# Softmax denominators inverted once as 128x32 and spread through memory, in a new order of steps

### What does this kernel compute?

```python
def _L0_attn_ref(x, w_qkv, w_out):               # x: 16 x 256 x 128, 16 heads of 8
    q, k, v = split_heads(x @ w_qkv)
    attn = softmax(einsum('bhnd,bhmd->bhnm', q, k) / sqrt(128), axis=-1)
    out = einsum('bhnm,bhmd->bhnd', attn, v)
    return merge_heads(out) @ w_out
def _L0_ffn_ref(x, ...):                         # router, top 2 of 8 experts, and a shared one
    ...
x = x + layernorm(attn(layernorm(x)))
x = x + layernorm(ffn(layernorm(x)))
```

### What was edited?

The denominators are loaded once each, 16 heads times 256 as a 128x32 tile, and inverted in that form. The inverses go to memory (rden_spill) and come back as 128x256, each row read eight times (rden_load). Norm waits for this load and no longer for the reciprocal. Blocks 0 and 15 keep their way.

```diff
-        den = ring(2, "den", [P, N])
+        den = ring(2, "den", [P, 32])
+        inv = ring(2, "inv", [P, 32])
...
+        inv_dram = [nc.dram_tensor(f"inv_dram{r}", [P, 32], F32).ap() for r in range(2)]
...
-                    rows = pv_dram[b % 2].rearrange("g (m k) n -> (g m) k n", k=16)
-                    sp.dma_start(den[b % 2][:], rows[:, 8:16, :]).then_inc(den_loaded[b % 2], DMA)
+                    rows = pv_dram[b % 2].rearrange("g (m k) (a r) -> (g m) k a r", k=16, r=32)
+                    sp.dma_start(den[b % 2][:], rows[:, 8]).then_inc(den_loaded[b % 2], DMA)
+                if (b := due(tick, "rden_spill")) is not None:
+                    sp.wait_ge(recip_done, b + 1)
+                    if b >= 3:
+                        sp.wait_ge(inv_loaded[b % 2], landed1(1, b - 2))
+                    sp.dma_start(inv_dram[b % 2], inv[b % 2][:]).then_inc(inv_spilled[b % 2], DMA)
+                if (b := due(tick, "rden_load")) is not None:
+                    sp.wait_ge(inv_spilled[b % 2], landed1(1, b))
+                    if b == 2:
+                        sp.wait_ge(direct_norm_done, 1)
+                    if b >= 3:
+                        sp.wait_ge(norm_done, b - 2)
+                    src = inv_dram[b % 2].rearrange("(m k a) r -> m k (a r)", m=16, k=1).broadcast_to([16, 8, N])
+                    sp.dma_start(rden[b % 2][:], src).then_inc(inv_loaded[b % 2], DMA)
...
-                        nc.vector.reciprocal(rden[b % 2][:], den[b % 2][:]).then_inc(recip_done, 1)
+                        nc.vector.reciprocal(inv[b % 2][:], den[b % 2][:]).then_inc(recip_done, 1)
...
-                    pool.wait_ge(recip_done, b + 1)
+                    pool.wait_ge(inv_loaded[b % 2], landed1(1, b))
```

The table TIMES is new as a whole, and most of the filler matmuls of blocks 1 to 5 are left out. Five of its lines:

```diff
-    "pv_copy": [764, 1048, 1420, 1784, 2180, 2608, 3036, 3624, 4052, 4504, 4872, 5336, 5876, 6212, 6644, 7096],
+    "pv_copy": [728, 1036, 1344, 1708, 2176, 2552, 3036, 3604, 3976, 4448, 4984, 5368, 5936, 6296, 6688, 7140],
-    "recip": [840, 1268, 1608, 1980, 2340, 2848, 3316, 3872, 4248, 4688, 5092, 5560, 6020, 6544, 6868, 7152],
+    "recip": [784, 1176, 1500, 1920, 2360, 2752, 3184, 3816, 4284, 4608, 5176, 5588, 6124, 6448, 6860, 7212],
+    "rden_load": [None, 1240, 1604, 2056, 2472, 2976, 3240, 3916, 4364, 4736, 5296, 5652, 6184, 6536, 6936, None],
-    "norm": [None, 1356, 1656, 2020, 2464, 2884, 3348, 3936, 4288, 4828, 5360, 5592, 6188, 6620, 6900, None],
+    "norm": [None, 1304, 1668, 2136, 2536, 3044, 3436, 3996, 4456, 4848, 5400, 5740, 6252, 6656, 6980, None],
-    "proj": [876, 1380, 1684, 2204, 2564, 3056, 3460, 3992, 4440, 4884, 5412, 5732, 6204, 6664, 6956, 7224],
+    "proj": [824, 1368, 1700, 2192, 2612, 3096, 3476, 4024, 4500, 4880, 5444, 5756, 6288, 6708, 7008, 7276],
...
-    "maxT": {0: 9, 2: 1}, "qk": {0: 2}, "s1_2": {0: 1, 1: 1}, "s1_3": {1: 1}, "s1_6": {2: 3, 3: 2}, "s2_3": {1: 4},
-    "s2_4": {0: 3}, "s2_5": {0: 4}, "sel1": {0: 3}, "xT": {0: 17, 3: 4, 5: 1},
+FILL = {"maxT": {0: 9}, "qk": {0: 2}, "s1_2": {0: 1}, "s2_4": {0: 3}, "s2_5": {0: 4}, "sel1": {0: 3}, "xT": {0: 17}}
```

More of the change, by code:

```diff
@@ L35 @@
 TIMES = {
[L36 to L68, removed]
[4 rows of a table removed]
-    "spill": [None, 296, 492, 572, 772, 1012, 1364, 1820, 2304, 2720, 3320, 3788, 4072, 4660, 5032, 5612],
-    "s1_2": [300, 488, 716, 988, 1276, 1672, 2144, 2520, 2936, 3448, 3892, 4408, 4836, 5272, 5748, 6196],
-    "qh_copy": [320],
[5 rows of a table removed]
-    "stack": [None, 368, 548, 707, 884, 1180, 1680, 1932, 2532, 3140, 3548, 3964, 4336, 4976, 5280, 5792],
[3 rows of a table removed]
@@ L85 @@
-    "load_minus": [404],
[3 rows of a table removed]
[L89 to L92, removed]
[11 rows of a table removed]
-    "load_wgu": [197],
[9 rows of a table removed]
-    "pv_copy": [764, 1048, 1420, 1784, 2180, 2608, 3036, 3624, 4052, 4504, 4872, 5336, 5876, 6212, 6644, 7096],
@@ L115 @@
-    "osel": [796, None, None, None, None, None, None, None, None, None, None, None, None, None, None, 7112],
-    "recip": [840, 1268, 1608, 1980, 2340, 2848, 3316, 3872, 4248, 4688, 5092, 5560, 6020, 6544, 6868, 7152],
-    "norml": [860, None, None, None, None, None, None, None, None, None, None, None, None, None, None, 7188],
-    "proj": [876, 1380, 1684, 2204, 2564, 3056, 3460, 3992, 4440, 4884, 5412, 5732, 6204, 6664, 6956, 7224],
-    "proj_copy": [888, 1400, 1764, 2220, 2604, 3120, 3500, 4004, 4456, 4908, 5432, 5784, 6220, 6684, 6980, 7240],
@@ L120 @@
-    "stats2": [904, 1436, 1840, 2256, 2664, 3136, 3512, 4064, 4508, 4924, 5496, 5880, 6232, 6696, 6988, 7248],
-    "load_bias": [198],
[10 rows of a table removed]
-    "pv_spill": [None, 1108, 1444, 1812, 2192, 2620, 3048, 3644, 4060, 4544, 4896, 5356, 5896, 6268, 6668, None],
-    "router": [1124, 1724, 2176, 2612, 3084, 3620, 4056, 4524, 4984, 5376, 5872, 6284, 6652, 6948, 7212, 7416],
-    "lg": [1136, 1736, 2208, 2676, 3100, 3636, 4076, 4572, 5004, 5404, 5888, 6300, 6672, 6960, 7228, 7428],
-    "den_load": [None, 1152, 1520, 1892, 2272, 2688, 3124, 3756, 4172, 4604, 4972, 5460, 5952, 6380, 6760, None],
@@ L136 @@
-    "gu0": [1156, 1756, 2216, 2696, 3108, 3660, 4104, 4596, 5020, 5420, 5912, 6320, 6688, 6972, 7236, 7436],
-    "pv_load": [None, 1164, 1576, 1900, 2268, 2796, 3260, 3712, 4152, 4612, 4960, 5472, 6016, 6316, 6792, None],
[3 rows of a table removed]
-    "rwz": [1204],
[4 rows of a table removed]
-    "top": [1308, 1832, 2616, 2972, 3576, 4032, 4492, 4988, 5388, 5736, 5980, 6496, 6700, 6996, 7257, 7433],
-    "ha1": [1340, 1940, 2376, 2772, 3276, 3792, 4228, 4732, 5132, 5588, 6008, 6444, 6764, 7044, 7294, 7496],
-    "hb1": [1352, 1964, 2384, 2828, 3304, 3820, 4244, 4744, 5148, 5604, 6012, 6456, 6776, 7052, 7300, 7508],
@@ L149 @@
-    "norm": [None, 1356, 1656, 2020, 2464, 2884, 3348, 3936, 4288, 4828, 5360, 5592, 6188, 6620, 6900, None],
[3 rows of a table removed]
-    "g_recip": [1428, 2296, 2784, 3180, 3596, 4108, 4576, 5060, 5492, 5836, 6152, 6488, 6904, 7028, 7258, 7477],
[4 rows of a table removed]
-    "weights": [1500, 2344, 2792, 3204, 3604, 4168, 4588, 5076, 5504, 5844, 6200, 6536, 6912, 7056, 7290, 7470],
[4 rows of a table removed]
-    "w_spill": [1552, 2388, 2852, 3248, 3668, 4208, 4648, 5156, 5548, 5940, 6260, 6592, 6932, 7080, 7380, None],
-    "tanh4": [1592, 2092, 2516, 2988, 3472, 3952, 4384, 4848, 5260, 5776, 6116, 6576, 6884, 7164, 7372, 7576],
@@ L165 @@
-    "w_load": [1612, 2448, 2900, 3296, 3736, 4252, 4724, 5200, 5584, 5984, 6280, 6640, 6992, 7128, 7400, None],
[6 rows of a table removed]
-    "down": [1804, 2636, 3156, 3532, 4020, 4476, 4948, 5468, 5812, 6252, 6572, 6880, 7160, 7260, 7572, 7612],
-    "down_copy": [1852, 2712, 3200, 3580, 4112, 4536, 4992, 5520, 5856, 6288, 6624, 6936, 7208, 7412, 7592, 7624],
[5 rows of a table removed]
-    "store": [2080, 3028, 3544, 3888, 4528, 4864, 5500, 5772, 6364, 6628, 6780, 7184, 7456, 7540, 7652, 7660],
-    "wsel": [7532],
-    "hwl0": [7588],
-    "hwl1": [7596],
@@ L183 @@
-    "hwl2": [7600],
-    "hwl3": [7604],
-}
-FILL = {
-    "maxT": {0: 9, 2: 1}, "qk": {0: 2}, "s1_2": {0: 1, 1: 1}, "s1_3": {1: 1}, "s1_6": {2: 3, 3: 2}, "s2_3": {1: 4},
-    "s2_4": {0: 3}, "s2_5": {0: 4}, "sel1": {0: 3}, "xT": {0: 17, 3: 4, 5: 1},
-}
+    "load_x": [0, 16, 8, 60, 64, 288, 396, 460, 716, 732, 1380, 1796, 1760, 2264, 2500, 3120],
+    "xT": [4, 140, 248, 316, 496, 780, 1012, 1484, 1820, 2456, 2900, 3356, 3844, 4360, 4852, 5268],
+    "lay0a": [12],
+    "load_wgu": [20],
+    "lay1": [24],
@@ new lines @@
+    "stats1": [28, 84, 104, 192, 208, 400, 448, 528, 1144, 1260, 1776, 2060, 2972, 3160, 3580, 4176],
+    "aggr1": [32, 92, 152, 220, 284, 404, 632, 940, 1196, 1756, 2048, 2700, 3152, 3332, 4116, 4200],
+    "lay0b": [36],
+    "rstd1": [40, 100, 156, 240, 368, 408, 664, 968, 1356, 1988, 2104, 2824, 3368, 3768, 4332, 4668],
+    "wqk": [44],
+    "wv": [48],
+    "minusm": [52],
+    "apply1": [56, 128, 232, 264, 480, 572, 756, 1420, 1724, 2040, 2468, 3056, 3424, 4080, 4548, 5104],
+    "qk": [68, 160, 268, 372, 524, 804, 1048, 1584, 2024, 2572, 3064, 3472, 3980, 4472, 4892, 5396],
@@ new lines @@
+    "xT_copy": [72, 148, 260, 328, 508, 792, 1028, 1508, 1856, 2540, 3012, 3376, 3864, 4384, 4876, 5356],
[9 rows of a table added]
+    "v_copy": [132, 224, 360, 472, 772, 980, 1396, 1748, 2288, 2744, 3256, 3692, 4224, 4672, 5148, 5712],
+    "va1": [136],
+    "sel3": [144],
+    "kh_copy": [164],
+    "ql_copy": [168],
+    "selq": [176],
+    "kl_copy": [180],
+    "rwz": [188],
+    "load_minus": [204],
[3 rows of a table added]
+    "spill": [None, 244, 352, 592, 744, 1056, 1440, 1828, 2304, 2732, 3416, 3700, 4172, 4676, 5068, 5660],
[3 rows of a table added]
+    "qh_copy": [276],
[4 rows of a table added]
@@ new lines @@
+    "stack": [None, 320, 436, 692, 832, 1244, 1620, 2076, 2588, 2928, 3508, 3944, 4376, 5008, 5320, 5884],
[3 rows of a table added]
+    "pickm": [348],
[3 rows of a table added]
```

(65 more changed lines are left out.)

### What did one profiled run look like?

The page is one execution under the profiler, slowest core; times in us unless marked ns, Lnnn a source line. Parts: engine busy times, 40 slices in busy tenths (PEclk is TensorE's granted clock), DMA queues, the critical chain, the costliest instruction groups (busy, mean ns, idle before and its releaser), DMA issues.

```text
span 368.8 us, 10013 instructions
## 1 busy us (share of the span) xinstructions
PE 350.2 (95%) x3288; PEld 227.3 (62%) x3288; DVE 317.2 (86%) x801; ACT 263.0 (71%) x501; POOL 199.2 (54%) x509
## 2 busy tenths in 40 slices
PE   8999999999999999999998999999999999997884
PEld 7856655544565556575757565656765556666674
DVE  8797688989999999999887999999999986664784
ACT  4752678689788868968876778778778878862230
POOL 7333052314664564768574464745773676757373
PEclk9999999999999999999999999999999999998999
DMA  2555866454665555355567554477365131422021
GB/s 84 139 146 133 201 182 116 132 116 130 159 179 101 161 144 134 113 116 157 132 185 165 152 120 127 129 169 175 85 178 141 29 117 39 111 63 72 4 72 43
DMA packets 59937, 45.63 MB, mean 124 GB/s; under 512 B 8983, under 2 KB 56983, under 8 KB 59887
## 3 DMA queue, kind: packets, MB, share of 16 engines
q1 hardware_dynamic: 59886, 45.00, 48.0%
HBM read 26.69 MB, written 17.81 MB: 121 GB/s over the span
## 4 chain that ended last, share of the span: by engine, by line
PE 53%; DVE 14%; issue 12%; POOL 10%; DMA 4%; ACT 3%; SPq 2%; POOLq 0%; DVEq 0%; ACTq 0%
PE pvp L688 10%; DVE mx L1080 7%; PE sc L672 6%; PE sc L656 6%; PE bank_d L847 5%; PE bank_d L873 5%; PE bank_d L695 4%; PE bank_d L848 4%; PE bank_a L741 3%; DMA den<-pv_dram 2%; DMA pv_dram<-pv_sb 2%; POOL rstd L1247 2%; POOL hidden L1333 2%; PE bank_d L815 1%; PE sc L637 1%
## 5 line engine op out<-in xcount | busy, mean ns | idle before, releaser
L1080 DVE TENSOR_REDUCE mx<-sc 128x4 f32<-128x1024 f32 x128 | 154.1, 1216 | 16.1 <-PE sc L656 15.3
L903 ACT ACTIVATE pr<-sc 128x1024 f32<-128x1024 f32 x128 | 130.7, 1024 | 24.5 <-PE sc L672 23.7
L688 PE MATMUL pvp<-pr,va 128*32 128x256 f32 x1024 | 68.5, 385 | 0.0
L847 PE MATMUL bank_d<-x3T,wg_sb 128*128 128x256 f32 x154 | 52.1, 420 | 1.6 <-DVE lg L1156 0.8
L672 PE MATMUL sc<-qs,ks 51*128 51x256 bf16 x512 | 49.7, 274 | 1.7 <-DMA qs<-mT 1.2
L656 PE MATMUL sc<-ks,qs 48*128 48x256 bf16 x512 | 49.6, 272 | 1.5 <-DVE mx L1080 1.1
L1333 POOL TENSOR_TENSOR hidden<-hidden,rwb 128x256 f32<-128x256 f32 x60 | 42.5, 734 | 12.2 <-DMA rwb<-rw_dram 12.1
L848 PE MATMUL bank_d<-x3T,wu_sb 128*128 128x256 f32 x154 | 45.8, 379 | 0.0
L688 PEld LDWEIGHTS pvp<-pr,va 128*32 128x32 f32 x1024 | 26.7, 109 | 25.1 <-issue 12.4
L1247 POOL TENSOR_TENSOR rstd<-vareps,mhalf 128x2 f32<-128x2 f32 x60 | 41.9, 698 | 0.0
L986 ACT ACTIVATE th<-bank_d 128x256 f32<-128x256 f32 x77 | 29.4, 382 | 15.3 <-PE bank_d L848 14.4
(11 more groups left out here) (145 smaller groups left out, 530.0 us busy)
## 6 DMA issues: line engine op xcount, KB each, us to landing
rwb<-rw_dram SPq DMA_DIRECT2D x30, 256.0 KB, 4.3
qk_dram<-parts SPq DMA_DIRECT2D x30, 192.0 KB, 2.6
qs<-qk_dram SPq DMA_DIRECT2D x30, 192.0 KB, 4.0
ks<-qk_dram SPq DMA_DIRECT2D x30, 192.0 KB, 4.4
qk_dram<-parts SPq DMA_DIRECT2D x30, 128.0 KB, 2.5
pv_dram<-pv_sb SPq DMA_DIRECT2D x14, 256.0 KB, 2.2
x_sb<-in_L_attn_x_dram SPq DMA_DIRECT2D x16, 128.0 KB, 2.7
qk_dram<-parts SPq DMA_DIRECT2D x30, 64.0 KB, 2.6
```

Source lines behind the costliest of these rows:

```text
L688: mm = pe.matmul(pvp[32 * j:32 * j + 32, g, :], values[:, X * c + 4 * g + j, 32 * tt:32 * tt + 32], pr[:, k, c * N:(c + 1) * N], start=(tt ...
L847: pe.matmul(dst[:, 0:N], wg_sb[:, ORDER[n], :], x3T[b % 2][:], start=True, stop=True)
L903: nc.scalar.activation(pr[:, 2 * s:2 * s + 2, :].rearrange("p k n -> p (k n)"), sc[PAIR["s2", b, s]][:].rearrange("p u c n -> p (u c n)"), ...
L1080: nc.vector.tensor_reduce(mx[b % 2][:, :, :, s].rearrange("p c u -> p u c"), sc[PAIR["s1", b, s]][:], AX.X, ALU.max).then_inc(max_done, 1)
```

### How long did it take before?

| | before |
|---|---|
| time, median of 3 runs (lowest to highest) | 368.73 us (364.95 to 369.83) |
| span of the profiled execution | 368.8 us |
| TensorE busy | 350.2 us (95%), 3288 matmuls |
| VectorE busy | 317.2 us (86%) |
| ScalarE busy | 263.0 us (71%) |
| GpSimd busy | 199.2 us (54%) |
| the chain that ended last | PE 53%, DVE 14%, issue 12%, POOL 10%, DMA 4% |

### What did the forecast say?

The prediction took TensorE as the bound and summed 368.7 - 7 (mode changes) - 2 (smaller reciprocals) + 1 (second trip) = 360.7 us, rounded to 360.5 us. The range was 351 to 369 us.

### What happened to the run time?

Run time stayed within half a per cent, up by 0.4%.

The changed kernel takes 369.65 us as the median of 20 runs (366.32 to 372.63), the kernel before 368.24 us (364.95 to 371.24): a ratio of 1.004, with a 95% interval of 1.0021 to 1.0059. The medians hold every execution, while the ratios leave out the few that took over 1.5% longer than the fastest of the same kernel. The profiled execution after has a span of 367.9 us and a time of 369.77 us. The time of a profiled execution lies some 1.9 us above its span, so the profile of before, with 368.8 us of span, is one of that kernel's longer executions. That is why the two spans stand the other way round than the times.

What follows compares the result with a forecast made beforehand.

Steps and rivals of the forecast that it cites:

- The step that failed: At norm and projection: two more transfers per block, 5.4 us latency less 1.5, hidden except near the end; charged 1 us.
- The saving of mode changes: On TensorE: three fewer tiling-mode changes per block, 0.15 us each over 15 blocks, saving 7 us.
- The small reciprocal: On VectorE: reciprocals shrink from 1743 ns to some 0.22 us, 21 us less work, only 2 us of it counted.
- TensorE as the bound: In the middle of the kernel: TensorE busy 38.94 and 39.24 of 40 us, about 1 us per 40 to give back.
- The way to the other side: Longer chain to the projection starves TensorE by 1 us per block, eating the gain: some 376 us; slower given 0.11.

### Why was the prediction wrong?

The change was forecast at 360.5 us, some 8 us faster; it took 369.65 us, 1.4 us slower than before.

**Main cause.** The new way of the denominators costs about 12 us, nearly all of it by the second trip, of the inverses through memory, and the gain of the rest is about 11. With the trip left out and nothing waiting for denominators or inverses, the same kernel in the same order takes 357.43 us against 368.24 before and 369.65 with the change. The 12.2 us fall into three parts: 5.6 us are waits for the data (with the reciprocal and norm reading a tile of ones and all transfers kept, 364.03 us), 3.5 us are SyncE's queue standing for the reciprocal and for the first landing (with the transfers kept but not waited for, 360.52 us), and 3.1 us are the 28 transfers being there at all. By the ratios to the kernel before the three are 4.6, 4.0 and 4.3 us; the intervals allow some 2 us either way on each. The 5.6 us hold a wait that isn't the trip's, VectorE's for the denominators' own load: with norm alone freed the kernel took 365.99 us, 3.7 us less, so up to 1.9 us of the 5.6 may be that load's, and the trip costs 10 to 12 us. No run left the trip out and kept that wait.

The traces agree with the size. From 80 to 320 us TensorE is idle for 11.5 us with the change and for 3.2 us without trip and waits, 8.3 us less, and 6.8 us at half clock are gone, which are worth 3.4 us: 11.7 us of the 12.2.

**The step that failed** is the one that charged the trip 1 us: "the new order leaves norm and projection late enough to hide it". It reckoned two landings of 2.7 us each, and those were right (2.0 and 2.4 us in the median). It left out that SyncE issues the transfers one after the other, in the order of the table. A reciprocal that ended at 147.6 us had its inverses sent at 153.4 and back at 161.2, by which time TensorE had stood 2.21 us at the projection. SyncE stood 8.8 us for reciprocals and 6.8 us for the inverses' landing, and whatever came behind, such as the stacked maxima, came later. The Trainium skill ("DMA: Bandwidth & Descriptors", in the section "Anatomy of one DMA — SWDGE (gpsimd) path") says of a transfer that GpSimd issues that any wait for a semaphore takes place on the issuing sequencer, ahead of the dispatch. The trace shows the same for SyncE: it has these 8.8 and 6.8 us there.

**A wait that wasn't forecast** is VectorE's at the small reciprocal, 9.5 us where the old reciprocals waited 1.6. It brought a stall of 2.33 us on TensorE. Taking this wait alone away gained nothing that can be measured (369.16 us); in that profile GpSimd waits 11.4 us for the inverses instead of 9.2. With norm's wait taken away too the time fell to 364.03 us.

**The clock** was not in the sum. The profile after has 17.4 us at the 1.2 GHz level against 4.4 before, 3.41 us of them behind each of the two longest stalls of the middle and 10.2 us ahead of 44 us. Half of the matmul time in such stretches is lost time: 7.7 us after, 1.5 before. Only the 6.8 us of the middle go with the waits. The 10.2 us in the start are there without the trip too, and with the fillers of before put back (371.99 us), but not in the old order with the new way of the denominators, so they belong to the new order; the 357.43 us hold them.

**The saving of mode changes** was forecast at three a block and 0.15 us each, 7 us in all. The sum held, its factors did so less, and that their errors cancel is luck. Among the matmuls that compute something the trace has 358 changes before and 294 after (modes as in the list of steps with the change), 64 fewer where 45 were forecast. Their busy time, less half of what ran at half clock, is 328.0 - 1.5 = 326.5 us before and 326.4 - 7.7 = 318.7 us after: 7.8 us, or 0.12 us for each change left out. This matmul time goes with the order and not with the denominators' way: it is 326.3 us in the old order with the new way, 319.2 in the new order with the old way and 318.2 in the new order without the trip. That all of it is the price of mode changes is an inference; nothing else of the order was varied by itself. The Trainium skill ("TensorEngine Tiling (Array Packing)", section "Key Properties") says that a change of the tiling mode drains TensorE. The trace agrees in so far as a score step takes 0.33 us behind other work and 0.22 us behind its like; it doesn't show a drain as such. The gain in matmul time is thus there in the trace.

**The small reciprocal** was forecast at 0.22 us by the ratio of elements and takes 0.35 us, and VectorE's busy time fell by 19.3 us where 21 were forecast. It was counted at 2 us because VectorE wasn't the bound. In the new order it is worth far more: with the 128x256 reciprocals that order takes 386.27 us, so there the new way of the denominators is worth 16.6 us, its trip included. Under the old order, with norm left right behind the reciprocal and the trip at places that weren't tuned, it costs 43 us (411.51); what small reciprocals without the trip would save there no run shows. Each half of the change alone is a loss in these runs, so what the halves bring alone can't be added up to what the pair brings.

**TensorE as the bound** was right for the kernel before (4.0 us idle of the 240 from 80 to 320 us) and less so for the one after (11.5 us). **The way to the other side** that the prediction named, TensorE starved by 1 us a block through the longer chain, is what happened, at about 12 us in 14 blocks instead of the 15 or 16 that were priced. It ate the gain and little more, so the time stayed within 2% of before, to which the prediction had given 0.37.

### What carries over to other kernels?

A round trip through memory costs more than its landings: count where its issues stand in the queue, what the queue waits for ahead of them, and which transfers come behind. In an order tuned until TensorE is full, a new dependency isn't hidden because some slack is seen in the table; every engine ahead of it runs in order, and the time from a step's end to its transfer's issue has to be read from the queue's own timeline. A new order and the work it was made for belong together, so what one of them brings alone says little about the pair.

### What did the runs show of the hardware that was not expected?

In the profile after, each of the two stalls of 2.2 and 2.3 us on TensorE was followed by 3.41 us at half clock, so each cost about 4 us in all, an estimate from these lengths. The same matmuls show it: the up pair (L858) took 0.43 us at 189 us and 0.85 us at 163 us in the chain. Two such stalls are as much as the 7.8 us of matmul time that the new order saves. The length of a stall alone didn't decide it: one of 1.76 us at 293 us was not followed by half clock, and with all waits for denominators and inverses taken away one of 1.52 us at 100 us was, for 6.83 us, and one of 1.49 us at 164 us was not.

A reciprocal of an eighth of the elements took a fifth of the time (352 against 1743 ns). From the two sizes, (1743 - 352) / (256 - 32) is 6.2 ns per element of a row, and 352 - 32 x 6.2 leaves some 150 ns that don't shrink, an estimate from two sizes alone.
